# Attention and ffn on one core: the normalized tokens transposed through the output accumulator's bank, layer norms split on GpSimd, the ffn started in step 30 on a ring of four banks

## The edit

- **Tokens for the attention.** Call 3 (batch 2) is transposed in step 8 and call 4 (batch 3) in step 16, call 5 (batch 0, for the ffn) in step 24: into bY, after `residual` has read it and before the next batch accumulates there. Until now that was steps 6, 7 and 12, into bB. Call 6 goes to step 29 into bA, calls 7 and 8 behind the loop into bO. `residual` moves up in VectorE's queue, from behind `o_lo(i, 0)` to right behind `q_norm(i+2)`. The first `project` of a batch waits for `x_lo` too; `keys` no longer does, except in step 4's call.
- **Layer norms on GpSimd.** `ln_rstd` moves ahead of `norm_p(i+1, 0)`; `ln_norm` is cut in two, one instruction between `norm_p(i+1, 0)` and `norm_p(i+1, 1)`, one behind the latter (call 4: in steps 6 and 7). `ctx_low` moves from steps 5 to 7 to steps 6, 11 and 19.
- **Ffn.** `turn_w(1)` to `turn_w(3)` are spread over step 30, `up(0)` runs in step 30, `up(1)` in step 31, `up(2)` and `up(3)` behind it. Four banks in a ring hold hidden blocks, and the two results of `sums_f` take turns in that ring. The layer norm of call 8 is spread over VectorE's queue around `hidden_lo(2)` and `hidden_lo(3)`. `sums_f(1)` adds two blocks directly, so GpSimd does 14 additions instead of 15. `down` signals each half of its four token tiles.

The diff, cut to its core:

```diff
-        wt_banks = [bA, bB, bA, bB]
-        h_banks = [bA, bB, bT[0]]
+        wt_banks = [bB, bA, bB, bA]
         f_banks = [[bS[0], bS[1]], [bO, bY]]
-        fs_bank = bT[1]
...
-        X_CALLS = [(0, bT[0]), (1, bB), (2, bB), (3, bB), (0, bB), (1, bB), (2, bB), (3, bT[1])]
-        X_AT = {4: 2, 6: 3, 7: 4, 12: 5, 20: 6, 28: 7}
...
+        FS_AFTER = [13, 15]
+        turns = [bB, bA, bT[0], bT[1]]
...
+        def h_turn(m):
+            return m + sum(m > after for after in FS_AFTER)
+
+        def h_bank(m):
+            return turns[h_turn(m) % 4]
...
+        def fs_turn(g):
+            return h_turn(FS_AFTER[g]) + 1
...
+        X_CALLS = [(0, bT[0]), (1, bB), (2, bY), (3, bY), (0, bY), (1, bA), (2, bO), (3, bO)]
+        X_AT = {4: 2, 8: 3, 16: 4, 24: 5, 29: 6}
...
+        LN_AT = {2: (1, 2), 5: (2, 3), 6: (3, 4), 10: (0, 5), 18: (1, 6), 26: (2, 7)}
+
+        CTX_AT = {6: 1, 11: 2, 19: 3}
...
-            def ln_norm(b, call):
+            def ln_norm(b, call, k):
                 gp.wait_ge(s_rstd, call)
-                for t in range(b * QT, (b + 1) * QT):
...
-                last.then_inc(s_xn, 1)
+                t = b * QT + k
+                last = gp.tensor_scalar(xn[:, t, :], xt[:, t, :], mv[:, t, 0:1], rstd[:, t:t + 1],
+                                        ALU.subtract, ALU.mult)
+                if k == QT - 1:
+                    last.then_inc(s_xn, 1)
...
+                if i in LN_AT:
+                    ln_rstd(LN_AT[i][1], LN_AT[i][0])
                 if pair(i + 1):
                     norm_p(i + 1, 0)
                 if i + 4 < PAIRS:
                     split_q_hi(i + 4)
                     split_q_lo(i + 4)
+                if i in LN_AT and i > 2:
+                    ln_norm(*LN_AT[i], 0)
+                if i == 7:
+                    ln_norm(*LN_AT[6], 1)
                 if pair(i + 1):
                     norm_p(i + 1, 1)
-                if i == 2:
-                    ln_rstd(2, 1)
-                if i == 5:
-                    ln_rstd(3, 2)
-                    ln_norm(2, 3)
-                if i == 6:
-                    ln_rstd(4, 3)
-                    ln_norm(3, 4)
-                if 5 <= i < B + 4:
-                    ctx_low(i - 4)
-                if i > PAIRS and i % PAIRS == 2:
-                    ln_rstd(B + i // PAIRS, i // PAIRS - 1)
-                    ln_norm(i // PAIRS - 1, B + i // PAIRS)
+                if i in LN_AT and i > 2 and i != 6:
+                    ln_norm(*LN_AT[i], 1)
+                if i in CTX_AT:
+                    ctx_low(CTX_AT[i])
...
-            for m in range(2 * HT - 1):
+            for m in range(2 * HT - 2):
...
-                if m == HT + 2:
+                if m == HT + 3:
                     rsqrt_f(0)
...
+                if i == STEPS - 2:
+                    weights(2)
...
-                if i == STEPS - 1:
-                    weights(2)
...
-                if i == STEPS - 2:
-                    weights(0)
...
+                if i == STEPS - 1:
+                    relu(0)
...
-                if 5 <= i < B + 4:
-                    ctx_copy(i - 4)
-            relu(0)
+                if i == STEPS - 3:
+                    weights(0)
+                if i + 1 in CTX_AT:
+                    ctx_copy(CTX_AT[i + 1])
+            relu(1)
             o_hi(STEPS - 1, 1)
-            relu(1)
-            for m in range(2 * HT):
+            hidden(0)
+            relu(2)
+            for m in range(1, 2 * HT):
                 hidden(m)
+                if m == 1:
+                    x_hi(7)
                 if m + 2 < 2 * HT:
                     relu(m + 2)
-                if m == 3:
+                if m == 4:
                     x_hi(8)
...
-                if n - 3 in X_AT:
+                if n - 3 in X_AT and X_CALLS[X_AT[n - 3] - 1][1] is bB:
                     pe.wait_ge(xl_done, X_AT[n - 3])
...
                     pe.wait_ge(x1_done, b)
+                    pe.wait_ge(xl_done, b + 2)
...
-                    pe.wait_ge(qn_done, STEPS)
+                    pe.wait_ge(kn_done, STEPS)
...
-                    pe.wait_ge(kn_done, STEPS)
+                    pe.wait_ge(xl_done, 6)
...
+            def h_free(turn):
+                m = turn - 4 - sum(turn - 4 >= fs_turn(g) for g in range(2))
+                if turn - 4 == fs_turn(0):
+                    pe.wait_ge(fv_done, 1)
+                else:
+                    pe.wait_ge(sl_done, m + 1)
...
+                if m >= 4:
+                    h_free(h_turn(m))
...
+                if i == STEPS - 2:
+                    turn_w(1)
...
+                if i == STEPS - 2:
+                    turn_w(2)
...
+                if i == STEPS - 2:
+                    turn_w(3)
+                    up(0)
                 if pair(i):
                     attend(i, 0)
+                if i == STEPS - 1:
+                    up(1)
                 if pair(i + 2):
                     turn_q(i + 2)
-                if i in X_AT:
+                if i == 4:
                     pe.wait_ge(kn_done, i + 3)
+                    turn_x(X_AT[i])
+                if i == STEPS - 3:
+                    pe.wait_ge(qn_done, STEPS)
+                    turn_x(X_AT[i])
+                if i in X_AT and i % PAIRS == 0:
+                    pe.wait_ge(x1_done, i // PAIRS)
                     turn_x(X_AT[i])
...
                     turn_w(0)
-                    turn_w(1)
-                if i == STEPS - 2:
-                    turn_w(2)
-                    turn_w(3)
...
+                for half in range(2):
+                    for t in range(2):
...
+                    last.then_inc(f2_done[half], 1)
...
             attend(STEPS - 1, 1)
-            up(1)
+            up(2)
             project(STEPS - 1, 0)
-            up(2)
+            up(3)
             project(STEPS - 1, 1)
+            pe.wait_ge(ol_done[1], STEPS)
+            turn_x(7)
             for m in range(2 * HT):
                 if m == 2 * HT - 1:
-                    sums_f(1)
+                    sums_f(1, h4[(2 * HT - 2) % 3], False, False)
+                    pe.wait_ge(h4_done, 2 * HT)
+                    sums_f(1, h4[(2 * HT - 1) % 3], False, True)
                 down(m)
-                if m + 3 < 2 * HT:
+                if m + 4 <= FS_AFTER[0]:
+                    up(m + 4)
+                if m == 3:
+                    pe.wait_ge(xl_done, 7)
+                    turn_x(8)
+                if m == FS_AFTER[0] - 3:
+                    h_free(fs_turn(0))
+                    pe.wait_ge(ha_done, HT)
+                    sums_f(0, ha[:, 0, :], True, True)
+                if FS_AFTER[0] - 3 < m < 2 * HT - 3:
                     up(m + 3)
-                if m == 2:
-                    turn_x(8)
-                if m == HT + 1:
-                    sums_f(0)
+                if m == 2 * HT - 3:
+                    h_free(fs_turn(1))
+                    pe.wait_ge(ha_done, 2 * HT - 2)
+                    sums_f(1, ha[:, 1, :], True, False)
...
+                if i == STEPS - 2:
+                    weights(1)
...
+                if i > 0 and i % PAIRS == 0:
+                    residual(i // PAIRS - 1)
...
-                if i > 0 and i % PAIRS == 0:
-                    residual(i // PAIRS - 1)
...
+                if i == STEPS - 2:
+                    weights(3)
+                if i == STEPS - 1:
+                    relu_square(0)
...
-            relu_square(0)
+
+            relu_square(1)
             o_lo(STEPS - 1, 1)
-            relu_square(1)
             hidden_lo(0)
             relu_square(2)
             hidden_lo(1)
+            x_lo(7)
             residual(B - 1)
+            relu_square(3)
+            hidden_lo(2)
             dve.wait_ge(x1_done, B)
             ln_first(B - 1)
             ln_second(B - 1, 2 * B)
-            ln_norm(B - 1, 2 * B)
-            for m in range(2, 2 * HT):
+            for m in range(3, 2 * HT):
                 if m + 1 < 2 * HT:
                     relu_square(m + 1)
                 hidden_lo(m)
                 if m == 3:
+                    ln_norm(B - 1, 2 * B)
+                if m == 4:
                     x_lo(8)
-                if m == HT + 2:
+                if m == FS_AFTER[0] - 2:
                     mean_square(0)
-                if m == HT + 4:
+                if m == FS_AFTER[0]:
                     finish(0, 0)
-                if m == HT + 5:
+                if m == FS_AFTER[0] + 1:
                     finish(0, 1)
```

More of the change, by code:

```diff
@@ L901, in down @@
                 if m == 0:
+                    pe.wait_ge(wT_dve, 2)
                     for u in range(2):
@@ L905, in down @@
                     pe.wait_ge(x1_done, B)
-                    pe.wait_ge(ol_done[1], STEPS)
-                for t in range(T4):
-                    dst = f_banks[g][t // 2][:, (t % 2) * DIM:(t % 2 + 1) * DIM]
-                    s = slice(t * P, (t + 1) * P)
-                    for part in (sTh, sTl):
```

(40 more changed lines are left out.)

86 lines of the change are left out of this document (26 added, 60 removed).

## The program it belongs to

```python
def _L0_xattn_ref(hidden_states, encoder_hidden_states, Wq, Wk, Wv, Wo, gq, gk):
    q = rmsnorm((hidden_states @ Wq).reshape(B, Sq, H, D), gq)
    k = rmsnorm((encoder_hidden_states @ Wk).reshape(B, Skv, H, D), gk)
    v = (encoder_hidden_states @ Wv).reshape(B, Skv, H, D)
    attn = jax.nn.softmax(jnp.einsum('bqhd,bkhd->bhqk', q, k) * scale, axis=-1)
    return jnp.einsum('bhqk,bkhd->bqhd', attn, v).reshape(B, Sq, H * D) @ Wo
...
def _L0_ffn_ref(x, W_fc, W_proj):
    h = jnp.square(jax.nn.relu(jnp.einsum('bsd,hd->bsh', x, ternary(W_fc))))
    return jnp.einsum('bsh,dh->bsd', _rms_norm(h), ternary(W_proj))
...
x = x + _L0_xattn_ref(_layernorm(x), ctx_1024, Wq, Wk, Wv, Wo, gq, gk)
x = x + _L0_ffn_ref(_layernorm(x), W_fc, W_proj)
```

## Baseline

| what | value |
|---|---|
| median of 3 runs | 366.35 us (365.19 to 366.36) |
| profiled execution | 365.14 us |
| its span, first to last instruction | 363.0 us |
| mean granted TensorE clock | 0.981 |
| PE / DVE / ACT / POOL busy | 91% / 74% / 74% / 58% |
| chain that ended last, by engine | PE 58%, DVE 14%, POOL 11%, issue 8%, ACT 5% |

### Profiler output for the unedited kernel

The page is one execution under the profiler, slowest core; times in us unless marked ns, Lnnn a source line. Parts: engine busy times, 40 slices in busy tenths (PEclk is TensorE's granted clock), DMA queues, the critical chain, the costliest instruction groups (busy, mean ns, idle before and its releaser), DMA issues.

```text
span 363.0 us, 8006 instructions
## 1 busy us (share of the span) xinstructions
PE 329.8 (91%) x2602; PEld 315.7 (87%) x2602; DVE 268.1 (74%) x564; ACT 270.3 (74%) x1056; POOL 210.5 (58%) x304
## 2 busy tenths in 40 slices
PE   7789798899779998999999989999998988959975
PEld 7789698899669998999999989999998988847764
DVE  2558486987667877888888788988886865775572
ACT  2778586988658887888888878888887875636660
POOL 3776568656576656666666655666546642054461
PEclk9999999999989999999999999999999999998996
DMA  7941017000000000000000000000000000000011
GB/s 228 360 152 43 8 39 264 15 0 3 0 0 3 3 0 2 3 1 3 1 2 2 1 2 2 2 2 2 1 3 1 3 0 2 2 0 0 3 58 58
DMA packets 10393, 11.51 MB, mean 32 GB/s; under 512 B 753, under 2 KB 9969, under 8 KB 10225
## 3 DMA queue, kind: packets, MB, share of 16 engines
q1 hardware_dynamic: 10064, 11.01, 9.2%
q10 hardware_dynamic: 288, 0.00, 0.0%
HBM read 9.96 MB, written 1.05 MB: 30 GB/s over the span
## 4 chain that ended last, share of the span: by engine, by line
PE 58%; DVE 14%; POOL 11%; issue 8%; ACT 5%; DMA 2%; DVEq 0%; SPq 0%; POOLq 0%; ACTq 0%
PE bT L737 5%; POOL rr L375 3%; PE bA L649 3%; PE bA L647 3%; PE bA L648 3%; DVE PTl L972 3%; PE bT L714 3%; POOL xn L343 3%; PE bO L647 3%; DVE qn L988 3%; PE bY L647 3%; PE bT L705 3%; PE bO L649 3%; PE bO L648 3%; PE bY L649 2%
## 5 line engine op out<-in xcount | busy, mean ns | idle before, releaser
L380 POOL TENSOR_SCALAR Pr<-Pr,rs 128x256 f32<-128x256 f32 x128 | 65.4, 522 | 70.6 <-DVE rs L1018 70.5
L516 ACT ACTIVATE Pr<-bS,nb 128x256 f32<-128x256 f32 x128 | 59.2, 472 | 0.0
L375 POOL TENSOR_TENSOR rr<-sse,mhalf 128x8 f32<-128x8 f32 x31 | 51.6, 1666 | 2.6
L1011 DVE TENSOR_REDUCE nb<-bS 128x2 f32<-128x512 f32 x64 | 44.1, 690 | 8.8 <-PE bS L649 5.4
L524 ACT ACTIVATE PTh<-bT 128x512 fp32r<-128x512 f32 x64 | 39.2, 614 | 14.5 <-PE bT L737 14.4
L972 DVE TENSOR_TENSOR PTl<-bT,PTh 128x512 fp32r<-128x512 f32 x64 | 43.5, 680 | 2.7 <-ACT PTh L524 2.7
L647 PE MATMUL bY<-WWh,Oh 128*128 128x256 f32 x128 | 41.3, 323 | 1.3 <-DVE WWl L972 1.3
L647 PE MATMUL bO<-PTh,ch 128*128 128x256 f32 x128 | 39.1, 306 | 2.5 <-DVE PTl L972 2.1
L530 ACT ACTIVATE Oh<-bO 128x256 fp32r<-128x256 f32 x64 | 25.3, 396 | 21.4 <-PE bO L649 21.1
L972 DVE TENSOR_TENSOR Ol<-bO,Oh 128x256 fp32r<-128x256 f32 x64 | 26.8, 418 | 18.2 <-ACT Oh L530 18.2
L737 PE MATMUL bT<-ident,Pr 128*128 128x128 f32 x256 | 38.4, 272 | 0.0
(11 more groups left out here) (186 smaller groups left out, 1156.6 us busy)
## 6 DMA issues: line engine op xcount, KB each, us to landing
Wqr<-in_L_xattn_Wq SPq DMA_DIRECT2D x8, 256.0 KB, 3.6
Wor<-in_L_xattn_Wo SPq DMA_DIRECT2D x2, 1024.0 KB, 8.7
Wkr<-in_L_xattn_Wk SPq DMA_DIRECT2D x8, 128.0 KB, 2.8
Wvr<-in_L_xattn_Wv SPq DMA_DIRECT2D x1, 1024.0 KB, 7.2
WvT<-in_L_ffn_W_fc SPq DMA_DIRECT2D x1, 1024.0 KB, 7.0
Wor<-in_L_ffn_W_proj SPq DMA_DIRECT2D x1, 1024.0 KB, 8.9
out<-xn SPq DMA_DIRECT2D x4, 256.0 KB, 2.2
...
```

The lines of the kernel that those rows point to most:

```text
L375: gp.tensor_tensor(rr[:, :], sse[:, :], mhalf[:, 0:2 * UT], ALU.pow).then_inc(r_done, 1)
L380: last = gp.tensor_scalar(Pr[u][:, t, :], Pr[u][:, t, :], rs[u][:, t:t + 1], 1.0, ALU.mult, ALU.mult)
L516: last = act.activation(Pr[u][:, t, :], bS[u][:, t * SKV:(t + 1) * SKV], ACT.Exp, bias=nb[u][:, t:t + 1], scale=1.0, accum_out=su[u][:, t: ...
L1011: dve.tensor_reduce(nb[u][:, :], bS[u][:, :].rearrange("p (t k) -> p t k", t=QT), AX.X, ALU.max, negate=True).then_inc(nb_done[u], 1)
```

## On the chip

The edit saved 5.5% of the run time.

| | before | after |
|---|---|---|
| median of the runs | 365.77 us (4 runs, 364.25 to 366.36) | 345.22 us (4 runs, 344.65 to 346.23) |
| ratio, after to before | | 0.945 (0.941 to 0.949) |
| profiled execution, its span | 365.14, 363.0 us | 346.23, 344.1 us |
| the loop, here from step 5 to the start of step 30 | 221.45 us | 206.31 us |
| the tail, from step 30 to the end | 63.85 us | 57.13 us |

The change takes 20.55 us off the median. The time forecast was 345.1 us. Between the two profiled executions 15.14 us went in the loop and 6.72 us in the tail; 3.04 us came back in step 3, about which the prediction says nothing. Together that is 18.8 of the 18.9 us between the spans.

A forecast was written before the change was run, and what follows sets the result against it. TensorE was taken to bound most steps, so only its stalls and low clock could go: 14.85 in the loop plus 6.4 in the tail, 21.25 off 365.14 gives 343.9, with the 1.2 offset 345.1 us; range 341 to 351.5.

The forecast's parts named there:

- the mechanism that was named: Loop: layer norms queued on GpSimd delay `norms`, hence `q_norm` and `turn_q`; `turn_x` waits for `kn_done`, `keys` for `x_lo`.
- no net: Steps 29 and 30: `turn_w(1)` only changes from one step to the other, with no net gain or loss.
- 1.3 for `attend(30, 1)`: Step 30: wait for `o_lo`, since its 0.86 cover now stands ahead of `attend(30, 0)`; 1.3 us (0.46 to 1.4).
- 1.9 for `down(3)`: Ffn: chain of 7.7 plus 0.4 of hops against 6.1 of TensorE work; wait 1.9 us (0 to 3.63).
- 1.5 around `turn_x(8)`: Ffn: VectorE's 3.5 behind `hidden_lo(3)` against 2.35 of TensorE work; wait with the joint 1.5 us (0.2 to 2.5).
- 1.1 for `down(13)` and `down(14)`: End of the ffn: without `up` as cover these two wait 1.1 us (0 to 2).
- 45.9 us: TensorE's work from the start of step 30 to the last `down`: 11.9 + 0.86 + 29.9 + 3.2.
- The 0.9 that I set aside for it: Tail: one stretch at the lower clock kept, as at the last `down` before; 0.9 us (0 to 1.8).
- VectorE did not become the bound: Rival, steps 8, 16 and 24: VectorE bounds them, each and its successor lose 1.5, 349.6 us; chance 0.14.
- The ffn's stall: Rival: the stall changes its name and the tail keeps 63.84, 351.5 us; chance 0.12.
- the parts fitted: Rival denied here: layer-norm parts don't fit GpSimd's gaps, five calls lose 1.4 each, 352.1 us; chance 0.05.
- the clock was granted in full: Rival denied here: new waits keep the clock low through the ffn, slower than before, 382 us; chance 0.04.

The follow-up runs named there:

- the two runs on GpSimd's order: Layer norms put back behind the second `norm_p` in the changed kernel, 354.13 us; the layer-norm reordering alone on the kernel before, 359.17 us.
- the kernel with the late ternary piece: Changed kernel with the ternary weight pieces begun a step later, 340.43 us; the same edit on the kernel before, 360.73 us.

## Looking back

### Why the prediction was right, and where its steps were not

**The median, 345.1 forecast, 345.22 measured.** So close a hit is luck. For the profiled execution the forecast was 343.9, and it took 346.23; the 3.04 us that step 3 added (below) are more than that difference. The 1.2 us by which the median of before lay above its profile were carried over, but the median of after lies 1.0 below its profile. The stages are the better test.

**Loop, 14.85 forecast, 15.14 measured.** Steps 6, 7, 11, 12, 19, 20, 27 and 28 became plain, through the mechanism that was named; the two runs on GpSimd's order put 9.5 us of it on the layer norms, and leave 5.7 (212.00 - 206.31) for the transposes, the move of `ctx_low` and `turn_w(1)`. Three sizes were off by a little. A `turn_x` in bY cost 0.44, not 0.55, below even the four issue times of 0.47. Steps 6, 11 and 19 are 0.15 longer than a plain step; that was `ctx_copy` at the end of ScalarE's step, which the prediction left out though the diff moves it, and moving it brought 8.20. And step 29 gave 0.45 by losing `turn_w(1)`, which "no net" left out on this side as on the other.

**Tail, 6.4 forecast, 6.72 measured, but not by its terms.** The last `down` was forecast to end 53.0 us behind the start of step 30 and ended at 339.99, 53.02 behind it. That is luck: two errors cancel. The waits were put too high: 1.3 for `attend(30, 1)` was 1.02, 1.9 for `down(3)` was 1.53, 1.5 around `turn_x(8)` was 0.24 and some longer instructions, 1.1 for `down(13)` and `down(14)` was 0.56. One reason stands in DVE's timeline of after: instructions of 0.69 in a row start 0.60 apart there (306.14, 306.75, 307.35, 307.94), and the sums counted each in full. TensorE's work was put too low: 45.9 us, where PE is busy for 49.57 in this stretch. Some 0.4 of the difference is the third `turn_w`, about 0.6 the last `down` at the low clock; the rest is spread over many joints between calls, 0.25 at the most at one of them; that an operand just arrives there is argued from the order and not shown. A `down` that had to wait takes 1.05 instead of 0.95, and `turn_x(8)` 0.60 where four transposes issue in 0.47. I had 0.4 for all joints together; some 2.6 would have been right.

**The layer norm of call 8.** The pair of `ln_norm` on VectorE took 1.70 beside GpSimd's additions, and 0.74 near the start, where GpSimd stood idle:

```profile
5.88 0.74 DVE L1015 TENSOR_SCALAR xn<-xt,mv,rstd 128x256 f32<-128x256 f32 x2 [0.84 <-POOL rstd L357]
...
311.89 0.69 DVE L1020 TENSOR_TENSOR WWl<-bT,WWh 128x512 fp32r<-128x512 f32 x1 [1.52 <-ACT Wor L586]
312.50 1.70 DVE L1015 TENSOR_SCALAR xn<-xt,mv,rstd 128x256 f32<-128x256 f32 x2
...
339.87 0.88 DVE L1128 SCALAR_TENSOR_TENSOR xn<-bO,fr,xt 128x256 f32<-128x256 f32 x2 [1.13 <-POOL fr L466]
```

These are rows of DVE's timeline of after. I had taken the 2.13 of the earlier trace rows; with `ln_rstd(8)` behind the third addition the pair took 2.52. The Trainium skill, SBUF — State Buffer, "Who interferes with whom", has VectorE and GpSimd block one another through a shared port pair, for VectorE instructions that have two inputs in SBUF or run in a mode that uses both port pairs. The long pair beside the additions agrees with that; in which mode it ran, and that the ports are the cause, no run here shows. The wait behind the pair was 0.24, not 1.5.

**The last `down` at the low clock.** The 0.9 that I set aside for it was not a cost, and `rsqrt_f` is not hidden behind the last `down`, as I had said. The last row above shows it: `finish` waits for the factor `fr` from GpSimd. In the kernel with the late ternary piece the last `down` ran at full clock, and its tail is 57.13 all the same. What binds there is `sums_f(1)`, `mean_square`, `rsqrt_f`. A low clock costs time at the end when it falls on `sums_f(1)`, as the 2.22 above shows.

**The rivals.** VectorE did not become the bound in steps 8, 16 and 24: it was busy 7.73 of 8.64 in step 8, not the 8.63 that I had summed up. That sum began from step 9's 7.25, and step 9 holds statistics of a layer norm that step 8 has not: the wrong step to add to, on the cautious side. The ffn's stall did not keep its size, the parts fitted, and the clock was granted in full from 69.3 to 339.0 us. Ahead of that it was low once, in step 3, where the prediction had said there would be none before step 30.

**Unforeseen: step 3.** SP's timeline of after, the DMA issues of Wqr and W_fc (start, time that the issue took):

```profile
55.27 1.36 SPq L308 DMA_DIRECT2D Wqr<-in_L_xattn_Wq  x1
56.67 0.64 SPq L334 DMA_DIRECT2D WvT<-in_L_ffn_W_fc  x1
```

The same two in SP's timeline of before:

```profile
55.35 0.43 SPq L289 DMA_DIRECT2D Wqr<-in_L_xattn_Wq  x1
55.83 0.47 SPq L315 DMA_DIRECT2D WvT<-in_L_ffn_W_fc  x1
```

ACT's timeline of after, the first ternary instruction with its wait:

```profile
64.23 0.42 ACT L552 ACTIVATE Wvr<-WvT 128x256 bf16<-128x256 f32 x1 [4.30 <-DMA WvT<-in_L_ffn_W_fc]
```

And in ACT's timeline of before:

```profile
62.82 0.42 ACT L535 ACTIVATE Wvr<-WvT 128x256 bf16<-128x256 f32 x1 [2.81 <-DMA WvT<-in_L_ffn_W_fc]
```

W_fc left SP at 56.67 instead of 55.83, because the issue ahead of it took 1.36 instead of 0.43, and needed 7.5 instead of 7.0 to land: 0.84 + 0.5 makes up the 1.4 by which the instruction started later. TensorE then stood 3.56, and 3.4 us of low clock followed at 65.9; in before it stood 2.06 in that step, and the clock stayed full. The difference of the medians hardly felt it, as both kernels pay for this wait: the late piece took about 5 us off either median. How much of before's 5 is step 3 stays open, since it is 2.3 of 4.9 between the two profiles.
